# Holding GpSimd's 32 gathers back until the fifth chunk of the K matrix has landed

## The chip, the cores and the metric

One Trainium2 chip, all 8 of its cores (cores 0 to 3 are one die, cores 4 to 7 the other). Each core runs the same program on its own 128 of the 1024 samples. The metric is the device time of the slowest core in microseconds (us); lower is better.

## The reference: what is computed

Per sample, 32 fields are looked up in 32 tables (64 floats a row), every pair of fields (r, c), r < c, is combined through a 64x64 matrix of its own into one number, and the 496 numbers and 16 context values go through three dense layers.

```
e = jnp.stack([tbl_0[ids[:, 0]], ..., tbl_31[ids[:, 31]]], axis=1)      # (1024, 32, 64)
p, q = e[:, ROW], e[:, COL]                                              # 496 pairs
z = jnp.sum(jnp.einsum('bpj,ipj->bpi', p, kernel) * q, axis=-1)          # (1024, 496)
h = jnp.concatenate([z, dense_ctx], axis=1)
h = jnp.maximum(h @ W_top1 + b_top1, 0.0)
h = jnp.maximum(h @ W_top2 + b_top2, 0.0)
y = h @ W_top3
```

## The kernel before

**Loads.** SP (its block starts at L155) issues, in this order and without waits between them: the ids, a small bias and context tile (`cw_sb`), and the K matrix in eight chunks (L163), each with a semaphore `k_loaded[n]` of its own. Chunk n holds field pairs 2n and 2n+1; the chunks grow, 128, 384, 640, 896, 1152, 1408, 1664 and 1920 KB (8 MB in all). Then SP waits until field 26 has landed and issues the weights of the first and second layer (`w1_sb`, L165, 1024 KB; `w2_pack`, L166, 514 KB).

**Gathers.** GpSimd (POOL) makes an identity matrix, waits for the ids and issues 32 indirect transfers (L174), one for each field, 128 rows of 256 bytes each (32 KB), each with a semaphore `field_loaded[f]`. After the last of them it waits for products and halves some of them (L189), from unit 20 of the 40 units on.

**Work.** The 16 field pairs k = 0 to 15 are cut into 40 units (pairs 0 to 3 are one unit each, later ones two or more). For pair k TensorE (PE) waits for fields 2k and 2k+1 and transposes them (L202, "turn"), ScalarE (ACT) copies the result to `field_t` (L283), PE multiplies it with the K columns of a unit (L215, after `k_loaded` of its chunk), VectorE (DVE) multiplies the result in PSUM with the field rows (L324) and sums blocks (L339); ACT sums the other blocks (L292). PE's order is written out: the turn of pair k stands 0 to 3 units ahead of the first unit of pair k, so the turn of pair 3 is ahead of unit 2 and that of pair 4 ahead of unit 3. PE is in order, so a turn that waits for a field holds all behind it. Three groups of 128 columns of z go through the first layer as they fill (L223, L237), the fourth at the end, and then the two small layers (L267, L273).

**Who waits for whom.** DVE's multiply of unit u waits for PE's matmuls of unit u alone. ACT's copy of a turn waits for PE's turn alone. PE waits for fields, chunks, copies, and a free one of three PSUM slots.

Of the kernel before, what the change touches and what calls it, by code (L numbers as in the profile page):

```python
# [18 lines left out]
assert ZCOLS == ZBLOCKS * P  # L19
CHUNKS = [(a, a + 2) for a in range(0, PAIRS, 2)]  # L20
W_AFTER = 26
CHUNK_OF = {k: n for n, (a, b) in enumerate(CHUNKS) for k in range(a, b)}


# [57 lines left out]
def build(nc, ids, tables, kmat, ctx_in, cw, w1, w2, out):  # L82
# [4 lines left out]
    with ctx:  # L87
# [3 lines left out]
        def sem(name):  # L91
            return ctx.enter_context(nc.semaphore(name))
# [28 lines left out]
        k_loaded = [sem(f"k_loaded{n}") for n in range(len(CHUNKS))]  # L121
# [27 lines left out]
        def dve_blocks(u, half=EMBED):  # L149
            k, r0, r1 = UNITS[u]  # L150
            return prod[:, u % PROD_SLOTS, :, ACT_BLOCKS[u]:r1 - r0, 0:half]
# [3 lines left out]
        @block.sync  # L155
        def _(sp):
            sp.dma_start(idx[:, :], ids).then_inc(ids_loaded, 16)
            sp.dma_start(cw_sb[:, :], cw).then_inc(cw_loaded, 16)
            for n, (a, b) in enumerate(CHUNKS):
                if n == 1:  # L160
                    sp.wait_ge(ones_set, 1)
                    sp.dma_start(ctx_sb[1:1 + CTX, :], ctx_in).then_inc(ctx_loaded, 16)
                sp.dma_start(k_sb[:, K_AT[a]:K_AT[b]], kmat[:, K_AT[a]:K_AT[b]]).then_inc(k_loaded[n], 16)  # L163
            sp.wait_ge(field_loaded[W_AFTER], 16)
            sp.dma_start(w1_sb[:, :, :].rearrange("p k f -> p (k f)"), w1).then_inc(w1_loaded, 16)  # L165
            sp.dma_start(w2_pack[:, :], w2).then_inc(w2_loaded, 16)  # L166
            sp.wait_ge(y_done, 1)
            sp.dma_start(out.rearrange("b one -> one b"), y_sb[:, :]).then_inc(stored, 16)
            sp.wait_ge(stored, 16)

        @block.gpsimd
        def _(pool):
            def gather(f):
                nc.gpsimd.indirect_dma_start(  # L174
                    out=rows[:, f, :], out_offset=None, in_=tables[f],
                    in_offset=bass.IndirectOffsetOnAxis(ap=idx[:, f:f + 1], axis=0),
                ).then_inc(field_loaded[f], 16)

            nc.gpsimd.memset(ident[:, :], 0.0).then_inc(ident_blank, 1)
            pool.wait_ge(ident_blank, 1)  # L180
            nc.gpsimd.affine_select(out=ident[:, :], in_=ident[:, :], compare_op=ALU.not_equal, fill=1.0, base=0,
                                    pattern=[[-1, P]], channel_multiplier=1).then_inc(ident_set, 1)
            pool.wait_ge(ids_loaded, 16)
            for f in range(FIELDS):
                gather(f)
            for u in HALVED:
                pool.wait_ge(prod_done, u + 1)
                blocks = dve_blocks(u)
                nc.gpsimd.tensor_tensor(blocks[:, :, :, 0:EMBED // 2], blocks[:, :, :, 0:EMBED // 2],  # L189
                                        blocks[:, :, :, EMBED // 2:EMBED], ALU.add).then_inc(pool_halved, 1)  # L190

        @block.tensor
        def _(pe):
# [11 lines left out]
            def make_unit(u):  # L205
                k, r0, r1 = UNITS[u]
                cols = slice(K_AT[k] + r0 * EMBED, K_AT[k] + r1 * EMBED)
                if u == FIRST_UNIT[k]:
                    pe.wait_ge(kept, TURNS.index(("pair", k)) + 1)
                    pe.wait_ge(k_loaded[CHUNK_OF[k]], 16)  # L210
                if u >= UNIT_SLOTS:
# [181 lines left out]
```

## Time and profile before

| | |
|---|---|
| time, median of 3 runs | 126.33 us (125.86 to 126.41) |
| the profiled execution | 125.87 us, span of its slowest core (core 3) 123.6 us |
| spans of cores 0 to 3 | 117.6, 122.1, 120.1, 123.6 us |
| spans of cores 4 to 7 | 99.1, 95.8, 96.3, 95.9 us |
| busy on core 3 | PE 65.2, DVE 59.3, ACT 55.6, POOL 43.2 us |

A span runs from the first to the last instruction of a core. The profiled execution lies 2.3 us over its longest span, and 0.46 us under the median of the runs. No engine is busy for more than 53% of the span of core 3, so what counts is where they wait.

### The profile page before, as it was taken

How to read it: one execution, taken by the hardware profiler on the slowest of the kernel's cores; microseconds unless marked ns; L12 is line 12 of the kernel's file. 1: busy time of each engine (PE TensorE's matmuls, PEld its weight loads, DVE VectorE, ACT ScalarE, POOL GpSimd, SP SyncE). 2: the span in 40 equal slices, each digit the busy share in tenths (PEclk: the TensorE clock that was granted, in tenths of full speed). 3: DMA queues.
4: the chain of work that ended last, by engine and by line, in shares of the span. 5: the costliest groups of instructions: out<-in, count | busy, mean ns of one | idle time of the engine just before them, and what ended most of it. 6: DMA issues, size and time to landing. Idle time of an engine off the chain costs nothing.

```text
span 123.6 us, 1176 instructions; the slowest of 8 cores (95.8 to 123.6 us)
## 1 busy us (share of the span) xinstructions
PE 65.2 (53%) x258; PEld 31.9 (26%) x258; DVE 59.3 (48%) x82; ACT 55.6 (45%) x415; POOL 43.2 (35%) x54
## 2 busy tenths in 40 slices
PE   0000479000001500999966619999609998746593
PEld 0000246000001100344232103743103632236490
DVE  0000120000000002998999995789963699999001
ACT  4000010000003000695868866759985869967411
POOL 3878777787878300000000000037540555200000
PEclk9999999999999999999999985599965799999959
DMA  2899999999935920000000000000000000000000
GB/s 28 176 250 293 261 320 327 381 290 321 283 93 135 373 55 0 0 3 0 0 0 0 5 0 0 3 0 3 0 0 0 3 0 0 5 0 0 0 0 0
DMA packets 2666, 11.14 MB, mean 90 GB/s; under 512 B 834, under 2 KB 979, under 8 KB 2020
## 3 DMA queue, kind: packets, MB, share of 16 engines
q1 hardware_dynamic: 1636, 10.02, 26.0%
q0 software_dynamic: 1024, 1.05, 3.9%
q14 instruction: 4, 0.03, 0.1%
q8 instruction: 2, 0.03, 0.1%
HBM read 11.07 MB, written 0.00 MB: 90 GB/s over the span
## 4 chain that ended last, share of the span: by engine, by line
another core or an unknown queue 25%; DVE 22%; PE 21%; issue 16%; ACT 14%; DVEq 0%; ACTq 0%
DVE prod L324 15%; ACT prod L292 13%; PE unit_ps L215 12%; DVE z L339 7%; PE h_ps L237 4%; PE unit_ps L267 3%; PE turn_ps L223 1%; PE turn_ps L202 1%; ACT field_t L283 0%; PE turn_ps L273 0%; DVE h L348 0%; ACT h L308 0%; ACT z_t L283 0%; ACT y_sb L313 0%
## 5 line engine op out<-in xcount | busy, mean ns | idle before, releaser
L324 DVE TENSOR_TENSOR prod<-unit_ps,rows 128x896 f32<-128x896 f32 (+6 forms) x40 | 39.9, 1003 | 53.9 <-remote 30.6
L292 ACT ACTIVATE prod<-prod 128x64 f32<-128x64 f32 x194 | 46.8, 243 | 12.5 <-DVE prod L324 12.4
L215 PE MATMUL unit_ps<-k_sb,field_t 64*128 64x448 f32 (+6 forms) x160 | 44.8, 671 | 12.5 <-ACT field_t L283 8.8
L292 ACT ACTIVATION_READ_ACCUMULATOR prod<-prod 128x1 f32 x194 | 36.3, 187 | 0.0
L174 POOL DMA_INDIRECT rows<-tbl_dram,idx x32 | 30.4, 949 | 9.7 <-issue 8.4
L189 POOL TENSOR_TENSOR prod<-prod 128x256 f32<-128x256 f32 (+2 forms) x16 | 12.1, 758 | 52.4 <-DVE prod L324 52.4
L283 ACT COPY field_t<-turn_ps 128x128 f32<-128x128 f32 x16 | 4.1, 254 | 46.4 <-remote 29.8
L215 PEld LDWEIGHTS unit_ps<-k_sb,field_t 64*128 64x128 f32 x160 | 16.3, 233 | 29.5 <-ACT field_t L283 11.8
L202 PE MATMUL turn_ps<-ident,rows 128*128 128x128 f32 x16 | 6.3, 394 | 32.1 <-ACT field_t L283 17.8
L339 DVE TENSOR_REDUCE z<-prod 128x8 f32<-128x512 f32 (+7 forms) x40 | 22.2, 564 | 0.7
L202 PEld LDWEIGHTS turn_ps<-ident,rows 128*128 128x128 f32 x16 | 2.6, 160 | 42.0 <-issue 42.0
L237 PE MATMUL h_ps<-z_t,w_sb 128*128 128x128 f32 x32 | 6.0, 344 | 0.9 <-ACT z_t L283 0.9
L237 PEld LDWEIGHTS h_ps<-z_t,w_sb 128*128 128x128 f32 x32 | 5.1, 244 | 4.5 <-issue 2.6
L223 PE MATMUL turn_ps<-ident,z 128*128 128x128 f32 x4 | 1.5, 381 | 8.9 <-ACT field_t L283 6.6
L267 PE MATMUL unit_ps<-h,w_pack 128*128 128x128 f32 x16 | 3.5, 413 | 0.5 <-ACT h L308 0.5
L348 DVE TENSOR_SCALAR h<-unit_ps,w_pack 128x128 f32<-128x128 f32 x1 | 0.4, 351 | 6.6 <-PE unit_ps L267 6.6
L267 PEld LDWEIGHTS unit_ps<-h,w_pack 128*128 128x128 f32 x16 | 3.3, 312 | 0.7 <-issue 0.7
L223 PEld LDWEIGHTS turn_ps<-ident,z 128*128 128x128 f32 x4 | 0.6, 160 | 10.2 <-DVE z L339 10.2
L258 PE MATMUL unit_ps<-ident 128*128 128x128 f32 x18 | 2.3, 281 | 1.4 <-DVE prod L324 1.4
L258 PEld LDWEIGHTS unit_ps<-ident 128*128 128x128 f32 x18 | 2.1, 192 | 1.6 <-DVE prod L324 1.6
L229 PE MATMUL h_ps<-ctx_sb,cw_sb 17*128 17x128 f32 x8 | 2.1, 436 | 0.0
L229 PEld LDWEIGHTS h_ps<-ctx_sb,cw_sb 17*128 17x128 f32 x8 | 1.8, 322 | 0.2 <-issue 0.2
(14 smaller groups left out, 5.8 us busy)
## 6 DMA issues: line engine op xcount, KB each, us to landing
k_sb<-kmat_dram SPq DMA_DIRECT2D x1, 1920.0 KB
k_sb<-kmat_dram SPq DMA_DIRECT2D x1, 1664.0 KB
k_sb<-kmat_dram SPq DMA_DIRECT2D x1, 1408.0 KB
k_sb<-kmat_dram SPq DMA_DIRECT2D x1, 1152.0 KB
w_sb<-w_dram SPq DMA_DIRECT2D x1, 1024.0 KB
k_sb<-kmat_dram SPq DMA_DIRECT2D x1, 896.0 KB
k_sb<-kmat_dram SPq DMA_DIRECT2D x1, 640.0 KB, 7.5
w_pack<-w_dram SPq DMA_DIRECT2D x1, 514.0 KB
```

Of the source, the lines that this page charges most:

```text
L174: nc.gpsimd.indirect_dma_start(out=rows[:, f, :], out_offset=None, in_=tables[f], in_offset=bass.IndirectOffsetOnAxis(ap=idx[:, f:f + 1], ...
L189: nc.gpsimd.tensor_tensor(blocks[:, :, :, 0:EMBED // 2], blocks[:, :, :, 0:EMBED // 2], blocks[:, :, :, EMBED // 2:EMBED], ALU.add).then_i ...
L202: nc.tensor.transpose(turn_bank, rows[:, 2 * k:2 * k + 2, :].rearrange("p f j -> p (f j)"), ident[:, :]).then_inc(turned, 1)
L215: last = nc.tensor.matmul(unit_ps[:, u % UNIT_SLOTS, n, 0:(r1 - r0) * EMBED], field_t[half, k, :], k_sb[half, cols], start=True, stop=True)
L229: nc.tensor.matmul(h1_ps[:, m, :], cw_sb[:, m * P:(m + 1) * P], ctx_sb[:, :], start=m == 0, stop=False, skip_group_check=True)
L237: last = nc.tensor.matmul(h1_ps[:, m, :], w1_sb[:, q, m * P:(m + 1) * P], z_t[:, q, :], start=False, stop=q == ZBLOCKS - 1, skip_group_che ...
L258: nc.tensor.matmul(warm_ps, ident[:, :], ident[:, :], start=True, stop=True)
L267: last = nc.tensor.matmul(h2_ps[m], w2_sb[:, k, m * P:(m + 1) * P], h1[:, k, :], start=k == 0, stop=k == H1 // P - 1)
L283: nc.scalar.copy(dst, turn_bank).then_inc(kept, 1)
L292: nc.scalar.activation(terms, terms, ACT.Copy, accum_out=z[:, col:col + 1]).then_inc(act_summed, 1)
L324: nc.vector.tensor_tensor(prod[:, u % PROD_SLOTS, :, 0:r1 - r0, :].rearrange("p h r j -> p h (r j)"), unit_ps[:, u % UNIT_SLOTS, :, 0:n], ...
L339: nc.vector.tensor_reduce(cols[:, :, r0 + a:r1], blocks, AX.X, ALU.add).then_inc(dve_summed, 1)
```

## The change

One wait is added on GpSimd: after the ids have landed and before the first gather, it waits until chunk 4 of K (the fifth) has landed. Nothing else is edited, and no instruction moves on any engine.

```
+GATHER_AFTER = 4
...
             pool.wait_ge(ids_loaded, 16)
+            pool.wait_ge(k_loaded[GATHER_AFTER], 16)
             for f in range(FIELDS):
                 gather(f)
```

GpSimd's instructions in program order, around its first gather, before the change (`k_loaded4` is the semaphore of chunk 4, `ids_loaded` that of the ids):

```order
L181 AFFINE_SELECT ident<-ident 128x128
L174 DMA rows<-tbl_dram,idx 128x64 [waits ids_loaded]
L174 DMA rows<-tbl_dram,idx 128x64 x31
L189 TENSOR_TENSOR prod<-prod 128x2x4x32 [waits prod_done] x2
L189 TENSOR_TENSOR prod<-prod 128x2x5x32 [waits prod_done] x2
```

and after it (all lines are 1 or 2 further down):

```order
L182 AFFINE_SELECT ident<-ident 128x128
L175 DMA rows<-tbl_dram,idx 128x64 [waits k_loaded4,ids_loaded]
L175 DMA rows<-tbl_dram,idx 128x64 x31
L191 TENSOR_TENSOR prod<-prod 128x2x4x32 [waits prod_done] x2
L191 TENSOR_TENSOR prod<-prod 128x2x5x32 [waits prod_done] x2
```

The first gather carries the new wait; the 31 others and the halvings are queued behind it.

## Rows read from the trace of the kernel before

**Rows 1.** Cores: us from first to last instruction, granted TensorE clock.
```profile
core 3: 123.6 us, clock 0.931
...
core 5: 95.8 us, clock 0.911
...
die 0 (median of its cores): 121.1 us, clock 0.943
die 1 (median of its cores): 96.1 us, clock 0.920
```

**Rows 2.** Timeline, PE of core 3: start, us, what [idle before <-releaser].
```profile
19.94 0.47 PE L202 MATMUL turn_ps<-ident,rows 128*128 128x128 f32 x1
20.34 1.44 PE L215 MATMUL unit_ps<-k_sb,field_t 64*128 64x320 f32 x4
39.59 0.45 PE L202 MATMUL turn_ps<-ident,rows 128*128 128x128 f32 x1 [17.81 <-ACT field_t L283]
```

**Rows 3.** Timeline, ACT of core 3, the copy of pair 3.
```profile
39.18 0.27 ACT L283 COPY field_t<-turn_ps 128x128 f32<-128x128 f32 x1 [20.81 <-remote]
```

**Rows 4.** Timeline, DVE of core 3, units 2 and 3.
```profile
48.65 0.82 DVE L324 TENSOR_TENSOR prod<-unit_ps,rows 128x640 f32<-128x640 f32 x1 [30.62 <-remote]
...
50.11 1.08 DVE L324 TENSOR_TENSOR prod<-unit_ps,rows 128x896 f32<-128x896 f32 x1
```

**Rows 5.** Timeline, DVE of core 5, units 2 and 3.
```profile
21.74 0.82 DVE L324 TENSOR_TENSOR prod<-unit_ps,rows 128x640 f32<-128x640 f32 x1 [3.56 <-PE unit_ps L215]
...
24.11 1.09 DVE L324 TENSOR_TENSOR prod<-unit_ps,rows 128x896 f32<-128x896 f32 x1 [0.83 <-PE unit_ps L215]
```

**Rows 6.** Windows, core 3: busy time and count by engine, PEclk, DMA share, GB/s.
```profile
core 3: us, PE busy (x) PEld busy (x) DVE busy (x) ACT busy (x) POOL busy (x), PEclk, DMA share, GB/s
...
19.00:36.00 17.00, 2.78 (x10) 1.40 (x9) 0.00 (x0) 0.00 (x0) 13.22 (x15) 1.00 0.91 297
36.00:39.00 3.00, 0.00 (x0) 0.00 (x0) 0.00 (x0) 0.00 (x0) 2.46 (x3) 1.00 0.33 58
39.00:46.00 7.00, 2.24 (x5) 0.69 (x5) 0.00 (x0) 1.22 (x9) 1.99 (x3) 1.00 0.64 230
46.00:50.00 4.00, 0.30 (x2) 0.31 (x4) 1.32 (x2) 0.62 (x5) 0.00 (x0) 1.00 0.00 0
```

**Rows 7.** Windows, core 0.
```profile
36.00:39.00 3.00, 2.29 (x9) 1.20 (x9) 0.00 (x0) 0.75 (x5) 2.24 (x3) 1.00 0.15 25
```

**Rows 8.** Timeline, DVE of core 0, unit 3.
```profile
45.49 1.09 DVE L324 TENSOR_TENSOR prod<-unit_ps,rows 128x896 f32<-128x896 f32 x1 [10.36 <-issue]
```

**Rows 9.** Timeline, POOL of core 5: gathers of fields 0, 9 and 31.
```profile
2.83 1.10 POOL L174 DMA_INDIRECT rows<-tbl_dram,idx  x1 [1.36 <-DMA idx<-ids_dram]
...
13.92 0.95 POOL L174 DMA_INDIRECT rows<-tbl_dram,idx  x1 [0.27 <-issue]
...
40.61 0.94 POOL L174 DMA_INDIRECT rows<-tbl_dram,idx  x1 [0.27 <-issue]
```

**Rows 10.** DMA issues, core 5: KB each, median us to landing.
```profile
k_sb<-kmat_dram SPq DMA_DIRECT2D x1, 1920.0 KB, 29.6
...
k_sb<-kmat_dram SPq DMA_DIRECT2D x1, 1152.0 KB, 14.3
w_sb<-w_dram SPq DMA_DIRECT2D x1, 1024.0 KB, 5.0
...
w_pack<-w_dram SPq DMA_DIRECT2D x1, 514.0 KB, 6.5
```

**Rows 11.** Timeline, SP of core 5.
```profile
2.50 4.42 SPq L163 DMA_DIRECT2D k_sb<-kmat_dram  x7
37.02 0.33 SPq L165 DMA_DIRECT2D w_sb<-w_dram  x1
```

**Rows 12.** Tile rows, core 5: its gathers from issue to landing.
```profile
DMA to landing us min/median/max: 2.4/7.9/10.1
```

**Rows 13.** Timeline, PE of core 5: turns of pairs 4 and 8.
```profile
21.82 0.45 PE L202 MATMUL turn_ps<-ident,rows 128*128 128x128 f32 x1
...
33.49 0.30 PE L202 MATMUL turn_ps<-ident,rows 128*128 128x128 f32 x1 [2.27 <-DMA rows<-tbl_dram,idx]
```

**Rows 14.** Waits of DVE, core 5: engine line waited for: us in total, times, longest us.
```profile
DVE prod L324 <- PE unit_ps L215: 25.9, 9, 12.8
```

**Rows 15.** Timeline, POOL, first halving (unit 20), core 5.
```profile
54.50 0.72 POOL L189 TENSOR_TENSOR prod<-prod 128x256 f32<-128x256 f32 x1 [12.95 <-DVE prod L324]
```

More of the change, by code:

```diff
@@ L21 @@
 W_AFTER = 26
+GATHER_AFTER = 4
 CHUNK_OF = {k: n for n, (a, b) in enumerate(CHUNKS) for k in range(a, b)}
@@ L183, in _ @@
             pool.wait_ge(ids_loaded, 16)
+            pool.wait_ge(k_loaded[GATHER_AFTER], 16)
             for f in range(FIELDS):
```

## The prediction, made before the changed kernel was run

> **What bounds the kernel now.** I read the spans of the cores first, because all eight do the same work. They don't take the same time: core 3 needs 123.6 us and core 5 95.8 us, and the medians of the dies are 121.1 and 96.1 us [rows 1]. So some 25 us of the time are not work, and the first question is where core 3 loses them.
>
> The timelines show it. On core 5 DVE multiplies unit 2 at 21.74 and unit 3 at 24.11 us [rows 5]. On core 3 PE starts the turn of pair 3 at 19.94 and the matmuls of unit 2 at 20.34 us [rows 2], as early as core 5, but ACT copies that turn only at 39.18 [rows 3] and DVE multiplies unit 2 only at 48.65 us, after 30.62 us idle [rows 4]. These two instructions wait for nothing but PE. The profile can't name who released them ("remote"). PE's next turn starts at 39.59, right behind ACT's copy [rows 2]. So on core 3 what PE had started did not become visible to ACT and DVE for 19 and 28 us. That the rows of PE show short durations is no objection: the ends of matmuls are modelled. The Trainium skill says this too (Perfetto Trace Analysis, Tensor Engine Instruction): the reported end is computed, and the semaphore update comes after it. By that page the stall may lie in the execution or in the update, and rows of PE alone don't tell which.
>
> From unit 3 on the two cores are alike: 123.6 - 50.11 = 73.5 us to the end on core 3 [rows 1, 4], 95.8 - 24.11 = 71.7 us on core 5 [rows 1, 5]. So the time of the kernel is the moment at which unit 3 gets through on die 0, plus some 73.5 us, plus 2.3 us between span and time.
>
> What ends the stall? The windows of core 3 show transfers at 297 GB/s until 36 us, 58 GB/s from 36 to 39, 230 GB/s from 39 to 46 (the weights and the last gathers) and nothing from 46 to 50 us [rows 6]. DVE comes back in that last stretch. The stall lies in the time of the transfers and ends 2 to 3 us after the last. The trace doesn't say which of them keeps it up: the stream of K (until 36 us), the gathers (until 46 us), or any traffic at all. On this everything depends.
>
> **The change, part by part.**
>
> *When the gathers start.* GpSimd issues the first at 2.83 us now [rows 9]. Chunk 4 (1152 KB) takes 14.3 us to land [rows 10]; it is the fourth of seven issues that take from 2.50 to 6.92 us [rows 11], so it is issued at about 4.2 and has landed at about 18.5 us. Some 8 gathers (0.25 MB) no longer share the road ahead of it, which at 297 GB/s [rows 6] is 0.8 us less: 17.7 us, and with the last of its 16 parts a little later. I take 17.8 us, so every gather is issued 15.0 us later; bounds 17 to 19.5 us, a shift of 14.2 to 16.7. The pace stays: 31 intervals from 2.83 to 40.61 us are 1.22 us each [rows 9]. Last issue at 55.6 us.
>
> *When fields land.* A gather takes 7.9 us at the median and 2.4 at the least [rows 12]. The long ones are those beside K. K now ends at about 6.2 + 29.6 = 35.8 us [rows 10, 11]. In the changed kernel about 7 gathers have landed by then instead of 25, so 18 x 32 KB = 0.58 MB are gone from its road, 1.9 us at 297 GB/s: K ends at about 34 us. Field 9 is issued at 13.92 now [rows 9] and PE turns pair 4 at 21.82 us [rows 13]. Then it is issued at 28.9 and would take 7.9 us beside K, but K is over at 34 and those that wait get through: I take 35 us (bounds 31.3, which is 2.4 us after the issue, and 36.8). The turn of pair 4 moves by 13.2 us and DVE's unit 3 from 24.11 to 37.3 us.
>
> *The floor, without any stall.* 37.3 + 71.7 = 109.0 us. Later gathers are then free of K and fewer are waited for: PE waits 2.27 us for pair 8 now [rows 13], and DVE's waits for PE are 25.9 us in all, 12.8 of them before the first unit and 3.56 and 0.83 before units 2 and 3 [rows 5, 14]. I take 1.5 us back of what is left. Floor: span 107.5, time 109.8 us. This is what die 1 should need, 11.7 us more than its 95.8 now, but die 1 is not the slowest.
>
> *What else stands behind the new wait.* POOL's halvings: POOL is free at about 56.5 us, and unit 20 comes at 54.50 now [rows 15] and some 12 to 13 us later then, 67, so it is covered by 10 us. SP's weights wait for field 26 and are issued at 37.02 now [rows 11], then at 52 us, and have landed 5.0 and 6.5 us later [rows 10], at about 59 us. The first group of z is used only near unit 19, next to the halvings, at about 66 us: covered by 7 us; without that cover PE would stand for each us it is late. The K stream itself is on the path nowhere: pair 4 needs chunk 2.
>
> *What becomes of the stall on die 0.* If it hangs on the K stream, or on K and gathers together, it is over when K is, at 34 us, and until about 33 us PE has nothing to do anyhow, since fields 6 and 7 land then. At the end of the transfers now DVE came back 2.65 us after 46 us [rows 4, 6]; the same lag takes it to 36.7 us, and as each thing PE did under the stall must come out first, I put unit 3 at 39 instead of 37.3 us. Then 39 + 73.5 - 1.5 = 111.0 us. The weights from 52 to 59 us are a second load of the size of K's, and the stretch from 39 to 46 us, with 230 GB/s, was one in which unit 2 did not come through [rows 4, 6]. All of its 7 us lost again is the upper bound, nothing the lower: I take 3 us. Span 114.0, time 116.3, say **116 us**. Bounds of this case: the floor, 109 us, and 122.
>
> *Row against rule.* From 36 to 39 us core 3 had 58 GB/s and core 0 25 GB/s, gathers almost alone [rows 6, 7], and yet DVE's unit 3 on core 0 came only at 45.49 us [rows 8]. Taken as it stands, the row says that gathers alone keep the stall up, and the sum by it is the second case below, 139 us. Against it: the stretch is 3 us long, the lag at the end was as long, and on core 3 the copy came through at 39.18 us, 3 us after K ended [rows 3]. The Trainium skill (DMA: Bandwidth & Descriptors, Latency and other measured facts) gives an HBM access 0.2 us on average and 2 us at high load; if PE's stuck path goes through such accesses, it clears when K's load goes, and the sum is the one above. No row here shows that latency.
>
> **The rivals.**
>
> *Gathers alone keep the stall up (slower).* Place: PE to ACT and DVE on die 0; it decides if the release still comes after the last gather. The tail moves as a whole by 15.0 us: last issue 55.6, DVE's unit 2 at 48.65 + 15.0 = 63.7 us, time 125.87 + 15.0 = 140.9 us. Under the stall a few units came through in 28 us, and here more of that time lies in light traffic, so I take 2 us off: 139 us, from 135 to 142. For it: rows 7 and 8, and that DVE never returned on core 3 before all had ended. Against it: 27 GB/s of gathers (32 KB each 1.22 us) are a tenth of the load.
>
> *Half of it.* The stall weakens with light traffic but does not go, or comes back in full with the weights at 52 us while all engines are busy. Units come through at part of the pace from 37 to 59 us: half of the 22 us lost gives 111.0 + 11 + 2.3 = 124 us, from 122 to 133 us.
>
> *No stall at all (faster).* The lighter first 18 us leave nothing in the stuck path, and die 0 runs like die 1: 109.8 us. It is the lower edge of the first case and counted there.
>
> *The change does nothing.* Excluded: the first gather goes at 2.83 us now, 15 us ahead of the chunk.
>
> **How the numbers follow.** First case (K keeps up the stall) 0.55, 109 to 122 us, most likely 116. Half of it 0.13, 122 to 133. Gathers keep it up 0.32, 135 to 142. From 109 to 140 us lie nearly all of the first, all of the second and over half of the third, some 8 in 10. The first case's own range is 109 to 122 us. A measurement of this kernel can tell about 0.5%, 0.6 us: the first case and about a third of the second are faster, 0.60; 0.02 fall within 125.7 to 127.0 us; 0.38 are slower.
>
> **What would show each step.** POOL's first gather at 17 to 19.5 us and the last near 55.6. The last chunk of K landing near 34 us. Die 1 spans of 106 to 109 us. On core 3 DVE's unit 2 and 3 at 36 to 40 us with a short wait in front of them for PE or a transfer; an idle stretch of ACT or DVE with a release that the profile can't name, anywhere from 52 to 60 us, is the second load. Die 0 and die 1 within 10 us of each other. I am wrong in the main step if DVE on cores 0 to 3 comes back only after 58 us; then die 0 ends near 137 us. I am wrong on the floor if gathers slow down when issued beside busy engines, which the pace of POOL would show.

## The result, and the profile after

| | before | after |
|---|---|---|
| time, median (lowest to highest) of 4 runs each | 126.09 us (125.34 to 126.41) | 136.78 us (135.99 to 137.75) |
| ratio after to before | | 1.086, 95% interval 1.075 to 1.097 |
| the profiled execution, its slowest core's span | 125.87 us, 123.6 us | 136.56 us, 134.8 us |

The changed kernel is slower by 10.7 us. Predicted were 116 us, a gain of some 10 us, and a range of 109 to 140 us: the time lies in the range, but the forecast went to the wrong side. (Executions in which one die ran at a lower granted clock than the other are left out of every interval; where only such or too few others were left, a number stands below without one.)

The spans of the changed kernel's cores, beside [rows 1]:

```profile
core 1: 134.8 us, clock 0.949
...
core 5: 110.2 us, clock 0.953
...
die 0 (median of its cores): 133.1 us, clock 0.942
die 1 (median of its cores): 110.8 us, clock 0.939
```

Both dies moved, die 0 by 12.0 us and die 1 by 14.7, at nearly the same clock as before. The gap between them, 25.0 us before, is still 22.3 us. So the stall on die 0 (the time in which its ACT and DVE wait for results of PE) is still there.

GpSimd (POOL) of core 1, its first, second and last gather (start, us, what, in brackets the idle time before and what ended it):

```profile
18.05 1.10 POOL L175 DMA_INDIRECT rows<-tbl_dram,idx  x1 [16.58 <-DMA k_sb<-kmat_dram]
19.41 0.94 POOL L175 DMA_INDIRECT rows<-tbl_dram,idx  x1 [0.27 <-issue]
...
55.79 0.94 POOL L175 DMA_INDIRECT rows<-tbl_dram,idx  x1 [0.27 <-issue]
```

The wait does what it says. The first gather starts 15.2 us later than in [rows 9], the pace is the same 1.22 us, and the last starts at 55.79 us, on the same core at 40.64 before.

ACT of core 1, its copies of pairs 3 and 4, and then DVE of core 1, units 2, 3, 4 and 5, beside [rows 3, 4]:

```profile
41.07 0.27 ACT L285 COPY field_t<-turn_ps 128x128 f32<-128x128 f32 x1 [7.17 <-issue]
...
55.63 0.27 ACT L285 COPY field_t<-turn_ps 128x128 f32<-128x128 f32 x1 [13.34 <-remote]
```

```profile
52.00 0.82 DVE L326 TENSOR_TENSOR prod<-unit_ps,rows 128x640 f32<-128x640 f32 x1 [17.95 <-issue]
...
62.19 1.09 DVE L326 TENSOR_TENSOR prod<-unit_ps,rows 128x896 f32<-128x896 f32 x1 [8.64 <-remote]
...
63.92 0.68 DVE L326 TENSOR_TENSOR prod<-unit_ps,rows 128x512 f32<-128x512 f32 x1
...
64.97 0.81 DVE L326 TENSOR_TENSOR prod<-unit_ps,rows 128x640 f32<-128x640 f32 x1
```

Unit 3, at 50.11 us on core 3 before [rows 4] and at 50.75 on core 1, now comes at 62.19. From there it is 134.8 - 62.19 = 72.6 us to the end, against 73.5 (core 3) and 71.4 (core 1) before. So nearly the whole loss lies ahead of unit 3. Both engines wait for PE. On the same core, the turn of pair 3 and the matmuls of units 2 and 3, then the turn of pair 4 with unit 3, and unit 4:

```profile
35.46 0.47 PE L204 MATMUL turn_ps<-ident,rows 128*128 128x128 f32 x1
35.87 1.44 PE L217 MATMUL unit_ps<-k_sb,field_t 64*128 64x320 f32 x4
41.48 0.45 PE L204 MATMUL turn_ps<-ident,rows 128*128 128x128 f32 x1 [4.17 <-issue]
41.85 1.87 PE L217 MATMUL unit_ps<-k_sb,field_t 64*128 64x448 f32 x4
55.95 1.23 PE L217 MATMUL unit_ps<-k_sb,field_t 64*128 64x256 f32 x4 [12.23 <-ACT field_t L285]
```

PE's rows put unit 2 at 35.87 us and DVE sees it at 52.00; unit 3 stands at 41.85 and DVE sees it at 62.19. So the times of PE's rows don't say when its results were out. And the transfers at that time, from the windows of core 1 (busy time and count of PE, PEld, DVE, ACT, POOL, then PEclk, DMA share, GB/s), beside [rows 6, 7]:

```profile
26.00:34.00 8.00, 3.47 (x13) 2.09 (x14) 1.37 (x4) 0.80 (x3) 6.11 (x8) 1.00 0.79 257
34.00:39.00 5.00, 3.31 (x13) 1.92 (x11) 0.05 (x1) 0.00 (x0) 3.92 (x5) 1.00 0.13 26
39.00:52.00 13.00, 2.24 (x5) 0.69 (x5) 0.00 (x0) 1.23 (x9) 10.19 (x11) 1.00 0.14 28
52.00:58.00 6.00, 2.05 (x7) 1.18 (x9) 1.51 (x2) 0.75 (x5) 3.77 (x4) 1.00 0.79 263
```

K is in by 34 us. From 39 to 52 us, 13 us long, nothing moves but gathers, 28 GB/s, and DVE does nothing at all. That is the clean stretch that the trace of before lacked, where it was 3 us long. On core 5 of die 1 the same gathers at the same time hurt nobody; DVE's units 2 and 3 there, beside [rows 5]:

```profile
37.07 0.82 DVE L326 TENSOR_TENSOR prod<-unit_ps,rows 128x640 f32<-128x640 f32 x1 [3.65 <-PE unit_ps L217]
...
39.27 1.09 DVE L326 TENSOR_TENSOR prod<-unit_ps,rows 128x896 f32<-128x896 f32 x1 [0.66 <-PE unit_ps L217]
```

### The profile page after: what moved, and what is told of

It reads as the page before. It is cut to its first block, busy times and chain, and to the rows that moved or that the text cites. A ratio compares the mean times of both kernels' runs of the same rounds, so it can differ in the third digit from the quotient of the medians.

```text
span 134.8 us, 1177 instructions; the slowest of 8 cores (110.2 to 134.8 us)
## 1 busy us (share of the span) xinstructions
PE 63.6 (47%) x258; PEld 31.2 (23%) x258; DVE 59.3 (44%) x82; ACT 55.5 (41%) x415; POOL 43.2 (32%) x54
## 3 DMA queue, kind: packets, MB, share of 16 engines
q0 software_dynamic: 1024, 1.05, 3.6%
## 4 chain that ended last, share of the span: by engine, by line
DVE 23%; issue 20%; PE 17%; DMA 16%; ACT 13%; another core or an unknown queue 6%; SPq 2%; POOL 1%; DVEq 0%; ACTq 0%; POOLq 0%
DVE prod L326 15%; ACT prod L294 12%; DMA k_sb<-kmat_dram 10%; PE unit_ps L217 9%; DVE z L341 7%; DMA rows<-tbl_dram,idx 6%; PE h_ps L239 3%; PE unit_ps L269 3%; SPq L164 1%; POOL rows L175 1%; PE turn_ps L225 1%; ACT field_t L285 1%; PE turn_ps L204 1%; SPq L163 0%
## 5 line engine op out<-in xcount | busy, mean ns | idle before, releaser
L217 PE MATMUL unit_ps<-k_sb,field_t 64*128 64x448 f32 (+6 forms) x160 | 43.6, 654 | 22.8 <-ACT field_t L285 19.4
L217 PEld LDWEIGHTS unit_ps<-k_sb,field_t 64*128 64x128 f32 x160 | 15.7, 224 | 39.5 <-ACT field_t L285 22.7
L341 DVE TENSOR_REDUCE z<-prod 128x8 f32<-128x512 f32 (+7 forms) x40 | 22.3, 567 | 0.7
```

The source lines that it names most:

```text
L217: last = nc.tensor.matmul(unit_ps[:, u % UNIT_SLOTS, n, 0:(r1 - r0) * EMBED], field_t[half, k, :], k_sb[half, cols], start=True, stop=True)
L341: nc.vector.tensor_reduce(cols[:, :, r0 + a:r1], blocks, AX.X, ALU.add).then_inc(dve_summed, 1)
```

## The experiments

The trace says that the stall lives without K. It doesn't say what in a gather makes it: the bytes, the queue, the scattered addresses, or the work of making a transfer from indices. Nor does it say whether PE's results are all held until some moment (a closed door) or come out late one by one (a drip). Nine kernels ask this in turn. Kernels 1 to 4 ran beside one run of the kernel before of 126.56 us, kernels 5 to 7 beside seven (median 124.52, 124.25 to 125.46 us), kernels 8 and 9 beside thirteen (median 124.62, 123.51 to 126.62 us).

### 1. All of K first

```
-GATHER_AFTER = 4
+GATHER_AFTER = 7
```

> The wait is put on the last chunk of K instead of the fifth, so that the first gather goes at about 31.5 us and no byte of K is in flight beside a gather. Theory G (gathers in flight hold PE's results back on die 0, whatever else flows): the stall moves with the gathers, 28.7 us later than before, less a few us of progress: 148 to 154 us, die 0 over 20 us behind die 1, which needs about 119 us. Theory GK (it takes gathers and the K stream together; the changed kernel had 16 us of both): no stall, DVE's unit 3 at about 47 us on all cores, 121 us.

Measured: 150.48 us, as expected if the gathers are the cause. The first gather of core 3 starts at 34.17 us, behind the last byte of K, the last at 71.97. DVE of core 3, units 2, 3 and 4, and a window of core 3 with no K in it:

```profile
51.34 0.82 DVE L326 TENSOR_TENSOR prod<-unit_ps,rows 128x640 f32<-128x640 f32 x1 [8.11 <-PE unit_ps L217]
...
65.20 1.09 DVE L326 TENSOR_TENSOR prod<-unit_ps,rows 128x896 f32<-128x896 f32 x1 [12.31 <-remote]
...
76.86 0.69 DVE L326 TENSOR_TENSOR prod<-unit_ps,rows 128x512 f32<-128x512 f32 x1 [9.85 <-remote]
```

```profile
35.00:69.00 34.00, 12.09 (x38) 5.89 (x38) 4.71 (x8) 4.31 (x29) 26.44 (x29) 1.00 0.15 27
```

In 34 us with 27 GB/s DVE does 8 instructions, four units, and no K is moving any more. Not all of it is stall. The first turn starts at 38.17 us, behind its fields, and up to the copy of pair 3, at 45.95 us on core 3 and 46.05 on core 5, core 3 keeps step. But from DVE's unit 1 at 42.35 us to its unit 4 at 76.86 only units 2 and 3 come through, at 28 GB/s until 69 us. K is neither the cause nor needed with it.

### 2. The same bytes, issued by GpSimd without indices

Rows 0 to 127 of each table are loaded instead of those the ids name; the look-up is left out.

```
-                nc.gpsimd.indirect_dma_start(
-                    out=rows[:, f, :], out_offset=None, in_=tables[f],
-                    in_offset=bass.IndirectOffsetOnAxis(ap=idx[:, f:f + 1], axis=0),
-                ).then_inc(field_loaded[f], 16)
+                nc.gpsimd.dma_start(rows[:, f, :], tables[f][0:P, :]).then_inc(field_loaded[f], 16)
```

> GpSimd issues 32 plain loads of the first 128 rows of each table in place of the gathers by index (the looked-up rows are left out), at the point of the kernel before. Theory Q (it is the transfers that GpSimd's own software queue makes, indexed or not): stall as before, 120 to 127 us, DVE's unit 2 after 40 us on die 0. Theory I (only indexed gathers): no stall, die 0 like die 1, about 98 us. If the plain loads are issued faster than one in 1.2 us, the stall under Q is shorter by as much.

Measured: 98.6 us. The loads of GpSimd on core 3, ACT's copy of pair 3 there, the queues (q0 carries these loads, q1 the rest) and the medians of the dies:

```profile
2.65 16.98 POOL L174 DMA_DIRECT2D rows<-tbl_dram  x32 [1.18 <-DMA idx<-ids_dram]
...
18.32 0.27 ACT L280 COPY field_t<-turn_ps 128x128 f32<-128x128 f32 x1 [2.09 <-PE turn_ps L199]
```

```profile
q1 hardware_dynamic: 1636, 10.02, 33.6%
q0 software_dynamic: 1024, 1.05, 4.1%
```

```profile
die 0 (median of its cores): 95.0 us, clock 0.919
die 1 (median of its cores): 94.1 us, clock 0.927
```

The same software queue carries the same 1024 packets and 1.05 MB as before, from the same engine, in under half the time (0.53 us for each load), beside the same K. The two dies are now alike. The stall is gone, and with it 28 us. So it is not the packets or their number, and not the queue alone. One doubt is left: these loads are over 17.0 us after the first, and before, core 3 shows the stall only from its copy of pair 3 on, more than 15 us after the first gather. Kernel 4 bears on it.

### 3. The same bytes, issued by SP behind K

Again rows 0 to 127, the look-up left out.

```
+            for f in range(FIELDS):
+                sp.dma_start(rows[:, f, :], tables[f][0:P, :]).then_inc(field_loaded[f], 16)
             sp.wait_ge(field_loaded[W_AFTER], 16)
...
-            for f in range(FIELDS):
-                gather(f)
```

> SP issues the same 32 plain loads on its own queue behind the eight chunks of K, and GpSimd issues nothing (the look-up is left out). The rows land behind K, from about 34 to 37 us. Theory Q (GpSimd's queue): no stall, die 0 and die 1 within 3 us, about 115 us. Theory L (the many small landings, 16 semaphore steps for each 32 KB, whoever issues them; or any traffic): die 0 still 8 us or more behind die 1 because the landings and the weights come while PE works, 122 us or more.

Measured: 116.9 us, near the 115 expected, all eight spans from 113.8 to 115.1 us. DVE of core 3, units 2 and 3:

```profile
41.63 0.82 DVE L324 TENSOR_TENSOR prod<-unit_ps,rows 128x640 f32<-128x640 f32 x1 [3.30 <-PE unit_ps L215]
43.83 1.09 DVE L324 TENSOR_TENSOR prod<-unit_ps,rows 128x896 f32<-128x896 f32 x1 [0.66 <-PE unit_ps L215]
```

The rows come in only behind the whole of K, DVE's first unit comes at 35.7 us, and there is no stall. Even fields that all land behind 8 MB of K give a faster kernel than gathers beside it.

### 4. Half the gathers

The even fields are gathered; the odd ones are loaded plainly by ACT's queue, rows 0 to 127, and not looked up.

```
-            for f in range(FIELDS):
+            for f in range(0, FIELDS, 2):
                 gather(f)
...
+            for f in range(1, FIELDS, 2):
+                nc.scalar.dma_start(rows[:, f, :], tables[f][0:P, :]).then_inc(field_loaded[f], 16)
```

> GpSimd gathers only the 16 even fields, at the pace and point of the kernel before; the 16 odd ones are plain loads on ScalarE's queue (their look-up is left out). Theory G and Q: the gathers are issued by 22.3 and landed by 31 us, the stall ends there or soon behind, DVE's unit 3 on die 0 by about 36 us, 106 to 112 us. Theory L or any traffic: the stall lasts until the weights have landed at about 42 us, 118 us or more.

Measured: 103.89 us, under the 106 to 112 expected; spans of die 0 99.0 to 102.1 us, of die 1 93.4 to 96.3. On core 3 the last of the 16 gathers starts at 22.20 us. DVE, units 2 and 3, and the window behind them:

```profile
27.30 0.82 DVE L326 TENSOR_TENSOR prod<-unit_ps,rows 128x640 f32<-128x640 f32 x1 [9.14 <-remote]
...
29.94 1.09 DVE L326 TENSOR_TENSOR prod<-unit_ps,rows 128x896 f32<-128x896 f32 x1 [1.10 <-PE unit_ps L215]
```

```profile
30.00:36.00 6.00, 4.88 (x25) 1.71 (x23) 5.86 (x9) 4.34 (x34) 0.00 (x0) 1.00 0.95 307
```

The stall is there while GpSimd gathers and is over 5 us after its last gather starts, though K streams on at 307 GB/s and PE, DVE and ACT work beside it. It is the mirror of kernel 1: K without gathers, no stall; gathers without K, stall. It also all but removes the doubt of kernel 2. The gathers here take 18.4 us (3.84 to 22.20), hardly more than the 17.0 of the plain loads, and yet the copy of pair 3 comes 9.5 us behind that of pair 2 (17.77 and 27.24), where in kernel 2 it came 2.4 us behind (15.96 and 18.32).

### 5. Gathers with indices, but of rows in sequence

Each gather still goes by indices, but these are 0 to 127, made on the chip; the look-up is left out.

```
-            sp.dma_start(idx[:, :], ids).then_inc(ids_loaded, 16)
+            sp.dma_start(ids_sb[:, :], ids).then_inc(ids_loaded, 16)
...
+            nc.gpsimd.iota(idx[:, :], pattern=[[0, FIELDS]], base=0, channel_multiplier=1).then_inc(ident_blank, 1)
+            pool.wait_ge(ident_blank, 2)
             pool.wait_ge(ids_loaded, 16)
```

> The gathers by index stay, at their point and pace, but every index tile holds 0 to 127 (made by GpSimd itself), so that each gather reads the first 128 rows of its table, as the plain loads did (the looked-up rows are left out). Theory M (making a gather by index on GpSimd is what holds PE's results back): stall as before, 124 to 129 us, die 0 over 20 us behind die 1. Theory A (scattered addresses in memory do it): no stall, 98 to 100 us.

Measured: 123.79 us against 124.52, spans of die 0 118.8 to 122.0 us, of die 1 96.1 to 97.8. DVE of core 1, units 2 and 3:

```profile
49.16 0.82 DVE L327 TENSOR_TENSOR prod<-unit_ps,rows 128x640 f32<-128x640 f32 x1 [29.82 <-remote]
50.63 1.08 DVE L327 TENSOR_TENSOR prod<-unit_ps,rows 128x896 f32<-128x896 f32 x1
```

The same rows of the tables as in kernel 2, and the stall as in [rows 4]. Where the rows lie doesn't matter. With kernel 2 this leaves that the transfer is made from indices; which step of that it is, isn't shown.

### 6. Held back less

```
-GATHER_AFTER = 4
+GATHER_AFTER = 1
```

> The wait of the changed kernel, but on the second chunk of K, which lands at about 7.9 us instead of 17 us. Theory G (the stall ends some 5 to 7 us after the last gather is issued): gathers start 5.1 us later than in the kernel before, and the time is 126.3 + 5.1 less some progress, 129 to 132 us. Theory K (holding gathers back from the K stream helps somewhere): under 126 us.

Measured: 126.77 us (one run) against 124.52; spans of die 1 101.8 to 103.4 us, 6 us more than before, of core 1 125.0 us. The first gather of core 1 starts at 8.68 us and the last at 46.43, 6 us later than before, but the time rises by 2.3 us only. I had expected 129 to 132 us. Die 0 moves by less than the shift. DVE of core 1, units 2 and 3, shows how it wins some back:

```profile
40.04 0.82 DVE L326 TENSOR_TENSOR prod<-unit_ps,rows 128x640 f32<-128x640 f32 x1 [15.30 <-remote]
...
52.42 1.09 DVE L326 TENSOR_TENSOR prod<-unit_ps,rows 128x896 f32<-128x896 f32 x1 [10.83 <-remote]
```

Unit 2 comes earlier than before, though its fields come later, and with 12 us from it to unit 3 the results seem to drip rather than to be shut off. That led to the last three kernels.

### 7. Eight PE instructions moved out of the stall

Ahead of the turn of pair 3, PE runs eight small matmuls (as the trace counts them) that open the first layer (L229). Here they stand ahead of the turn of pair 10.

```
-                    if k == 3:
+                    if k == 10:
                         open_layer1()
                     turn_pair(k)
```

> The kernel before, with the eight matmuls of the context (and their eight weight loads) moved from ahead of the turn of pair 3 to ahead of that of pair 10. Theory R (under the stall PE's results come out in order, one instruction in about 1.2 us): 16 instructions less stand ahead of the turn of pair 3, ACT copies it by about 24 us on every core of die 0 instead of 24 to 41, units 2 and 3 are through before the last gather, and the time falls by 1 to 4 us, to 122 to 125 us. Theory B (PE's results are let through only at moments that have nothing to do with how many instructions are ahead): ACT's copy stays where it was and the time does not change, 126 us.

Measured: 121.34 us median (120.51 to 122.19, 4 runs) against 124.52 (124.25 to 125.46, 7 runs); the two sets don't touch. The profiled execution took 121.39 us, 0.975 of 124.52. It is faster than both kernels of the comparison. ACT of core 3, the copies of pairs 3 and 4, beside [rows 3]; then DVE of core 3, units 2, 3 and 4:

```profile
19.97 0.27 ACT L283 COPY field_t<-turn_ps 128x128 f32<-128x128 f32 x1 [1.29 <-issue]
...
31.31 0.27 ACT L283 COPY field_t<-turn_ps 128x128 f32<-128x128 f32 x1 [10.11 <-remote]
```

```profile
28.39 0.82 DVE L324 TENSOR_TENSOR prod<-unit_ps,rows 128x640 f32<-128x640 f32 x1 [11.31 <-issue]
...
42.22 1.09 DVE L324 TENSOR_TENSOR prod<-unit_ps,rows 128x896 f32<-128x896 f32 x1 [12.29 <-issue]
...
49.50 0.69 DVE L324 TENSOR_TENSOR prod<-unit_ps,rows 128x512 f32<-128x512 f32 x1 [5.47 <-remote]
```

Eight matmuls that PE's rows show at 2.07 us busy were worth 39.18 - 19.97 = 19.2 us to the copy behind them on core 3, and 3.7, 18.3 and 9.4 us on cores 0, 1 and 2. On core 3 unit 2 comes 20.3 us earlier and unit 3 7.9 us, and unit 4 about when the stall ends.

### 8. The eight instructions doubled

```
                     if k == 3:
                         open_layer1()
+                        open_layer1()
```

> The kernel before with PE's eight small matmuls that open the first layer (L229) run twice, ahead of the turn of pair 3; the second set starts the sums anew, so the result is unchanged. It adds 8 matmuls and 8 weight loads to PE's queue inside the stall. Theory R (under the stall PE's results come out at a fixed pace for each instruction, about one in 1.2 us): on die 0 ACT's copy of pair 3, at 39.2 us on core 3, comes 6 to 10 us later or at the end of the stall near 45 us, DVE's unit 2 on cores 0 and 2 some 5 to 10 us later; die 1 within 2 us of before; time up by 1.5 to 5 us. Rival F (the results are held back for a fixed stretch of time, however many instructions PE has in its queue): the eight matmuls cost their 2.1 us of busy time and are hidden in the stall, the time within 0.5% of before.

Measured: 125.42 us median of 10 runs, ratio 1.011 (95% 1.007 to 1.016). That is more than no change, some 1.4 us, but short of the 1.5 us expected at the least. The copy of pair 3 on cores 0 to 3, at 23.79, 40.54, 30.40 and 39.18 us before, comes at 26.08, 49.42, 44.96 and 48.05 us: 2.3, 8.9, 14.6 and 8.9 us later. On core 3:

```profile
48.05 0.27 ACT L284 COPY field_t<-turn_ps 128x128 f32<-128x128 f32 x1 [30.47 <-remote]
```

A stall of fixed length, the rival, would leave it where it was. Only two of the four lie in the 6 to 10 us expected, and those two, on cores 1 and 3, come where the stall ends, so they may be cut short by it. DVE's unit 2 was expected 5 to 10 us later on cores 0 and 2: it moves from 42.29 to 47.81 us on core 2, but on core 0 only from 33.59 to 33.76. The time moves little since the stall ends near 49 us anyway: DVE's unit 2 on core 3 moves only from 48.65 to 48.83 us.

### 9. The same move in the changed kernel

```
-                    if k == 3:
+                    if k == 10:
```

> The changed kernel with the same eight matmuls moved from ahead of the turn of pair 3 to ahead of that of pair 10, behind the stall. Theory R: sixteen PE instructions less between 33 and 36 us on core 1, so ACT's copy of pair 3 (41.07 us) and DVE's unit 2 (52.00) come 5 to 9 us earlier on die 0, and one unit more gets through before the last gather; as in the kernel before, where the same edit gave 3.2 us, the time falls by 2 to 5 us, to 132 to 135 us. Rival F: no change, 136 to 137.5 us. Under both it stays slower than the kernel before by 6 us or more, since the stall still ends 4 to 7 us after the last gather at 55.8 us.

Measured: 135.13 us median (134.10 to 136.52, 6 runs), without an interval, and not run beside the changed kernel, whose 136.78 us come from another group of runs. DVE of core 1, units 2, 3, 4 and 5:

```profile
36.45 0.83 DVE L326 TENSOR_TENSOR prod<-unit_ps,rows 128x640 f32<-128x640 f32 x1 [1.92 <-issue]
...
45.52 1.09 DVE L326 TENSOR_TENSOR prod<-unit_ps,rows 128x896 f32<-128x896 f32 x1 [7.52 <-remote]
...
57.18 0.69 DVE L326 TENSOR_TENSOR prod<-unit_ps,rows 128x512 f32<-128x512 f32 x1 [9.85 <-issue]
...
63.76 0.82 DVE L326 TENSOR_TENSOR prod<-unit_ps,rows 128x640 f32<-128x640 f32 x1 [5.43 <-remote]
```

Unit 2 is 15.6 us earlier than in the changed kernel, unit 3 16.7 and unit 4 6.7 us. The move works at the front as in kernel 7, and by more than the 5 to 9 us expected. Little of it reaches the end, because the stall still holds unit 5: it comes at 63.76 us, only 1.2 us earlier, and from there core 1 needs 69.6 us against 69.8. The time is 1.6 us lower, under the 2 to 5 expected. Cores 0 to 3 were granted a clock of 0.83 to 0.84 in this execution against 0.91 to 0.95 in the changed kernel's. On core 1 that cost nothing behind unit 5. On core 3 unit 5 comes 1.6 us earlier (63.12 for 64.72) and the span is only 0.5 us shorter (132.8 for 133.3), so the lower clock may have cost some 1 us there; these runs don't settle it.

### What the runs show together

On one line per kernel with gathers: the slowest core of die 0, when its last gather starts, and what remains to the end of its span.

| kernel | last gather starts | span | rest |
|---|---|---|---|
| 4, half the gathers (core 3) | 22.20 | 102.1 | 79.9 |
| before (core 3) | 40.59 | 123.6 | 83.0 |
| 8, eight matmuls doubled (core 3) | 40.55 | 122.6 | 82.1 |
| 7, matmuls moved out (core 3) | 40.69 | 119.1 | 78.4 |
| 5, rows in sequence (core 1) | 41.19 | 122.0 | 80.8 |
| 6, held until chunk 1 (core 1) | 46.43 | 125.0 | 78.6 |
| after, held until chunk 4 (core 1) | 55.79 | 134.8 | 79.0 |
| 9, after, matmuls moved out (core 1) | 56.00 | 133.4 | 77.4 |
| 1, held until chunk 7 (core 3) | 71.97 | 148.6 | 76.6 |

Shown: the slowest core of die 0 ends 77 to 83 us after GpSimd starts its last gather by index, with K in flight or without, with scattered rows or with rows in sequence. On core 5 of die 1, which waits for fields but is not held, the same rest is 55.2 us before, 54.8 after, 50.7 in kernel 1 and 72.9 in kernel 4: its end does not hang on the last gather. Without such gathers (kernels 2 and 3) both dies are alike. Shown too, in kernel 7 on all four cores of die 0: while the gathers are made, what PE has in its queue decides how late its results come out.

Not shown: through what the gathers reach PE, whether PE works slowly or its results are reported late, and why only cores 0 to 3 suffer. Nor is it shown what starts the hold. It is not the first gather: before, core 3's copies of pairs 0, 1 and 2 at 13.26, 15.77 and 18.10 us are as early as core 5's at 12.73, 15.93 and 18.01, with gathers being issued since 2.8 us, and in kernel 1 the hold is first seen some 13 us after the first gather. A length of time, a number of gathers or PE's first dense stretch of work would all fit. Nor is there one pace: eight more matmuls with their weight loads moved the copy behind them by 2.3 to 14.6 us in kernel 8, and from one held unit to the next, a turn and four matmuls, it is mostly 10 to 14 us in kernels 1, 6, 7 and after.

## Why the prediction was wrong

**The failed step is "What becomes of the stall on die 0".** I let the stall hang on the K stream, or on K with the gathers, and so let it end at 34 us; the gathers alone keep it up. K's stream did end by 34 us, as worked out, and DVE's unit 3 on core 1 came at 62.19 us, not at 39. The evidence for the true case stood in the text: core 0 in a stretch with 25 GB/s, and its unit 3 only at 45.49 us [rows 7, 8]. The trace of before had more: DVE of core 0 multiplied unit 2 at 33.59 us, before K had ended, which a door closed by K doesn't allow. I set against it that the stretch was only 3 us long and that a copy got through on core 3 at 39.18 us, 3 us after K's end [rows 3]. Kernels 7 and 8 show what that copy was: not a door that opened when K ended, but the result of the turn behind eight matmuls in PE's queue, which came out late like those ahead of it. Without the eight matmuls ahead of it, it is there at 19.97 us; with sixteen, at 48.05.

**The rule that was weighed.** By the rows, the sum was 139 us; by a path that clears when K's load goes, 116. Measured were 136.8 us. Kernel 1 decides for the rows: two units in the 26 us from 43 to 69 us, at 28 GB/s. Kernel 4 confirms it from the other side, with engines at work beside 307 GB/s. The Trainium skill (DMA: Bandwidth & Descriptors, Latency and other measured facts) has HBM accesses slow at high load, and no run here shows that latency. Load is not what stalls this kernel, so the path that I built on it had no place in the sum.

**The rival "Gathers alone keep the stall up" came true**, at 139 us (135 to 142) against 136.8, and I had given it 0.32. Of its two terms the shift was right: 15.0 us worked out, 15.2 measured. What "a few more units come through" is worth was mis-sized: I took 2 us off, and the time moved 10.7 instead of 15.2 us, so it is 4.5 us. Unit 2, put at 63.7 us on core 3, came at 49.07 there and at 52.00 on core 1. The reason given, lighter traffic, is not borne out: on core 3 it is 13.8 us from unit 2 to unit 3 in kernel 7, with K in flight for the first 6 of them (28.39 to 42.22, 316 GB/s until 34 us), and 13.9 us in kernel 1 with no K at all (51.34 to 65.20). What is seen is that more is done when the stall ends. Before, the eight matmuls that open the first layer, the turn of pair 3 and unit 2 took core 3 from 18 us to 48.65. Now, on core 1, the same take from 33.6 us, behind the copy of pair 2, to 52.00, and unit 3 is through before the end too. Why the same instructions were held less long this time is open.

**When the gathers start** was right: 17.8 us (17 to 19.5) worked out, 18.05 on core 1 and 17.67 on core 5. The last starts at 55.79 and 55.43, put at 55.6.

**When fields land, and the floor,** was too early by 2 us and 3 us. I put the turn of pair 4 at 35 us on a transfer, field 9, which landed at about 34 on core 5 (issued at 28.8, 5.2 us to landing). The turn stands behind PE's own work:

```profile
27.57 0.45 PE L204 MATMUL turn_ps<-ident,rows 128*128 128x128 f32 x1 [27.57 <-DMA rows<-tbl_dram,idx]
...
30.68 0.44 PE L204 MATMUL turn_ps<-ident,rows 128*128 128x128 f32 x1 [1.61 <-issue]
...
32.80 0.45 PE L204 MATMUL turn_ps<-ident,rows 128*128 128x128 f32 x1 [0.30 <-issue]
33.17 2.07 PE L231 MATMUL h_ps<-ctx_sb,cw_sb 17*128 17x128 f32 x8
...
36.95 0.47 PE L204 MATMUL turn_ps<-ident,rows 128*128 128x128 f32 x1
```

The turns of pairs 0, 1 and 2 start within 0.2 us behind the landings of fields 1, 3 and 5, which took 8.4, 9.1 and 8.8 us from their issue, at about 27.4, 30.6 and 32.7 us (the profile names the field only at the first). From 32.80 on PE has no gap: turn, eight matmuls, turn, unit 2, 4.2 us to the turn of pair 4. I followed field 9 and left out the early fields, which take 8 to 9 us beside K, and what queues in PE behind them. Unit 3 then comes at 39.27 instead of 37.3 us. The 1.5 us that I took back of later waits were about half there, 110.2 - 39.27 = 70.9 us against 71.7 before [rows 1, 5]. Die 1 needs 110.2 to 111.7 us, not 106 to 109.

**What else stands behind the new wait** was covered, as said. The weights of core 5 are issued at 51.85 and 52.22 us (worked out: 52) and land 4.8 and 6.1 us later, near 58 (59). Its first halving starts at 68.61 us (67) behind a 12.23 us wait for DVE.

**"Half of it"** is not what happened either. Its mechanism was the nearer one, since units do come through one by one under the stall, but they do so with K in flight and without, and don't speed up when K is gone; its 124 us were too low.

## What to carry to other kernels

When engines of some cores wait without a named releaser, compare the same instruction on a core that is not held, and then look for the longest stretch in which only one of the suspects is active; if the trace has only a short one, that is the first experiment, before the sum. A lag that goes on when one suspect has ended may be the other suspect's, or a queue that drains late: move instructions from ahead of the first late one and see whether it moves. In this kernel gathers by index are best begun at once (each of the three delays tried cost time), and while they run PE's queue should hold only what the next result needs.

## What the runs showed of the hardware

- 32 gathers by index, made by GpSimd in 1.22 us each, hold up what PE hands to ACT and DVE on cores 0 to 3 and not on cores 4 to 7. 32 plain loads of the same 1024 packets through the same queue, 0.53 us each, do not: 98.6 us instead of about 126.
- The hold is a drip, not a door. Eight matmuls of 2.07 us busy time were worth 3.7 to 19.2 us to the copy behind them on cores 0 to 3 (kernel 7), and a turn and a unit of 2.3 us in PE's rows (0.45 and 1.87) mostly took 10 to 14 us to come out: busy time of PE in such a stretch is no measure of its work.
- The hold lasts 5 to 8 us longer than gathers are started (DVE's unit 2 on core 3 at 27.30 us against 22.20 in kernel 4, at 48.65 against 40.59 before), and sets in only some time after the first of them, 15 us before and 13 us in kernel 1.
- K's stream alone disturbs no hand-over between engines on either die: at 307 GB/s in kernel 4, once the gathers were done, and beside the plain loads of kernel 2.
- Moving the eight matmuls is worth 2.5% of the time of the kernel before (121.39 against 124.52 us) and touches no transfer.
